# Loads, zeroes, row copies and the last routing of an attention stage put in another order; an expert stage with tokens on partitions

## What was changed

At the start, SyncE loads image 0 alone, and the other seven images behind the row copies of image 0. TensorE waits for those seven ahead of image 1's centring, not ahead of image 0's turn. For the first group of heads ScalarE issues half of the 20 row copies. GpSimd's first zeroes wait for the loads and no longer for the first convolution. For the last image's routing, the three groups of tiles have a bank each, as before, but no longer wait for one another; VectorE copies the rows into the other buffer with the other flag, and the second scatter reads that one. In the limited experts the second matmul has the hidden values as its stationary side and the weights as its moving side, so that tokens come out on partitions; the transposes, the bank and the two copies for them go, and VectorE adds the bias `b2`, loaded to all partitions, while it moves the result out of two alternating banks.

```diff
@@ -127,7 +127,7 @@
         n = 3 * b + g
         if n == 0:
             pe.wait_ge(self.ready, 4)
-        if g > 0:
+        if g > 0 and b < B - 1:
             pe.wait_ge(self.summed, b * TPI + CUTS[g])
             pe.wait_ge(self.taken, 2 * n)
         for k, t in enumerate(range(CUTS[g], CUTS[g + 1])):
@@ -287,6 +287,13 @@
             self.link(dve, dve.tensor_reduce(self.slot_f[:, j], self.picked[:, :, :], AX.X, ALU.add))
         dve.tensor_copy(self.slot[:, b % 2], self.slot_f[:, :, :]).then_inc(self.slots_ready, 1)
 
+    def copy_last(self, dve):
+        b = B - 1
+        dve.wait_ge(self.sent_again[(b + 1) % 2], 16 * TPI * (B // 2))
+        dve.wait_ge(self.normed, TPI * B)
+        dve.tensor_copy(self.xt[:, (b + 1) % 2, :, 0:C], self.xt[:, b % 2, :, 0:C]).then_inc(self.dest_ready, 1)
+        dve.tensor_scalar(self.xt[:, (b + 1) % 2, :, C], self.token[:, b * TPI:(b + 1) * TPI], -float(TOP), float(EMPTY - 1), ALU.mult, ALU.add).then_inc(self.dest_ready, 1)
+
     def second(self, dve, b):
 
         dve.wait_ge(self.sent[b % 2], 16 * TPI * (b // 2 + 1))
@@ -318,10 +325,10 @@
             pool.wait_ge(self.slots_ready, b + 1)
             pool.wait_ge(self.normed, TPI * (b + 1))
         else:
-            pool.wait_ge(self.dest_ready, b + 1)
+            pool.wait_ge(self.dest_ready, b + 1 if b < B - 1 else B + 1)
         done = (self.sent if j == 0 else self.sent_again)[b % 2]
         for t in range(TPI):
-            pool.indirect_dma_start(self.rows, bass.IndirectOffsetOnAxis(ap=self.slot[:, b % 2, j, t:t + 1], axis=0), self.xt[:, b % 2, t, :], None,
+            pool.indirect_dma_start(self.rows, bass.IndirectOffsetOnAxis(ap=self.slot[:, b % 2, j, t:t + 1], axis=0), self.xt[:, (b + (j if b == B - 1 else 0)) % 2, t, :], None,
                                     bounds_check=self.rows.shape[0] - 1, oob_is_err=False).then_inc(done, 16)
 
     def all_sent(self, pool):
@@ -419,8 +426,7 @@
 
             @block.sync
             def _(sp):
-                for b in range(B):
-                    sp.dma_start(X[:, b * N:(b + 1) * N], d["x"][b]).then_inc(x_in if b else w_in, 16)
+                sp.dma_start(X[:, 0:N], d["x"][0]).then_inc(w_in, 16)
                 for t in rep_in:
                     t.prime(sp)
 
@@ -431,12 +437,15 @@
                         group = HG * b + hg
                         if group >= REPS:
                             conv_done.wait(sp, (group - REPS) // HG, 4 * ((group - REPS) % HG + 1))
-                        for h in range(4):
+                        for h in range(2 if group == 0 else 4):
                             for dx in range(NDX):
                                 sp.dma_start(rep[HD3 * dx:HD3 * (dx + 1), group % REPS, h, :],
                                              pad[SLOT * h + BASE[hg]:SLOT * h + BASE[hg] + HD3, hg, dx:dx + PADLEN]).then_inc(rep_in[hg].sem, 16)
 
-                for b in range(B):
+                copies(0)
+                for b in range(1, B):
+                    sp.dma_start(X[:, b * N:(b + 1) * N], d["x"][b]).then_inc(x_in, 16)
+                for b in range(1, B):
                     copies(b)
                 conv_done.wait(sp, B - 1, 16)
                 for to, of in gated_loads(d, w12, w3):
@@ -450,7 +459,7 @@
 
                 router.number_tokens(pool)
                 first, later = clearing(d["zeros"], scratch[0]), clearing(d["zeros"], *scratch[1:])
-                conv_done.wait(pool, 0, 1)
+                pool.wait_ge(w_in, N_LOADS)
                 for to, of in first:
                     pool.dma_start(to, of).then_inc(cleared, 16)
                 pool.wait_ge(cleared, 16 * len(first))
@@ -624,8 +633,8 @@
                 router.assign2(dve, B - 1)
                 router.assign3(dve, B - 1)
                 router.assign4(dve, B - 1)
+                router.copy_last(dve)
                 router.own(dve)
-                router.second(dve, B - 1)
                 router.own_out(dve, proj_ps)
 
             @block.scalar
@@ -676,6 +685,11 @@
                     act.activation(den[:, j, :], nd_banks[s][j][1][:, :], ACT.Identity, bias=eps[:, 1:2]).then_inc(den_ready.sem, 1)
 
                 front(0, True)
+                pad_ready.wait(act, 0, 5)
+                for h in (2, 3):
+                    for dx in range(NDX):
+                        act.dma_start(rep[HD3 * dx:HD3 * (dx + 1), 0, h, :],
+                                      pad[SLOT * h + BASE[0]:SLOT * h + BASE[0] + HD3, 0, dx:dx + PADLEN]).then_inc(rep_in[0].sem, 16)
 
                 def turn(i, first, last):
                     to_sbuf(i, 0, 0)
@@ -725,6 +739,8 @@
                     t.prime(pe)
 
                 def center_half(b, j, first):
+                    if b == 1:
+                        pe.wait_ge(x_in, 16 * (B - 1))
                     if not first:
                         out_ready.wait(pe, b - 1, j + 1)
                     pe.matmul(norm_banks[j][0][:, :], center[:, :], cols(b, j), start=True, stop=True).then_inc(xc_done.sem, 1)
@@ -886,7 +902,6 @@
                     apply(i, 2, 0, s2, last)
 
                 pe.wait_ge(taps_made, 2)
-                pe.wait_ge(x_in, 16 * (B - 1))
                 for i in range(B):
                     turn(i, i % 2, i == 0, i == B - 1)
                 project(B - 1, 1, 1)
@@ -2082,14 +2097,15 @@
     NPART = 2 * len(PARTS)
     with mem:
         sb = mem.sb
-        w1, w2, bias = sb("w1_e", [P, 2, F1]), sb("w2_e", [P, 2, FC, C]), sb("bias_e", [P, 2, FC + 1])
+        w1, w2, bias = sb("w1_e", [P, 2, F1]), sb("w2_e", [P, 2, FC, C]), sb("bias_e", [P, 2, FC])
+        b2 = sb("b2_e", [P, 2, C])
         xin = sb("xin_e", [P, 2, CAP_TILES, ROW])
         xT = sb("xT_e", [P, 2, HALF])
         hid = sb("hid_e", [P, FC, HALF])
-        yT = sb("yT_e", [P, HALF])
         y = sb("y_e", [P, 2, 4, C])
         dest = sb("dest_e", [P, 2, CAP_TILES], I32)
-        pT, h0, h1, h2, h3, pY, pB = mem.banks("ps_e", 7)
+        pT, h0, h1, h2, h3, pY0, pY1 = mem.banks("ps_e", 7)
+        pY = [pY0, pY1]
         pH = [h0, h1, h2, h3]
 
         def sem(s):
@@ -2099,11 +2115,10 @@
             return Sig(nc, sems, "e_" + s, per)
 
         x_in = [sig(f"x_in{k}", 16) for k in range(2)]
-        w_in = [sig(f"w_in{k}", 48) for k in range(2)]
+        w_in = [sig(f"w_in{k}", 64) for k in range(2)]
         xT_done, xT_ready = sig("xT_done", NPART), sig("xT_ready", NPART)
         h_done, h_ready = sig("h_done", NPART * FC), sig("h_ready", NPART * FC)
-        y_done, yT_ready = sig("y_done", NPART), sig("yT_ready", NPART)
-        b_done, y_ready = sig("b_done", NPART), sig("y_ready", NPART)
+        y_done, y_ready = sig("y_done", NPART), sig("y_ready", NPART)
         dest_ready, y_sent = sig("dest_ready", 2), sig("y_sent", NPART)
         out_sem = [sem(f"y_out{u}") for u in range(2)]
         TURNS = E1 // 2
@@ -2128,11 +2143,12 @@
                 with sp.Fori(0, TURNS) as i:
                     for k in range(2):
 
-                        b_done.wait(sp, i, NP * (k + 1) - NPART)
+                        y_ready.wait(sp, i, NP * (k + 1) - NPART)
                         e = 2 * i + k
                         sp.dma_start(w1[:, k, :], d["moe1_w1"][bass.ds(e, 1)].rearrange("a p n -> p (a n)")).then_inc(w_in[k].sem, 16)
                         sp.dma_start(w2[:, k], d["moe1_w2"][bass.ds(e, 1)].rearrange("a p f c -> p (a f) c")).then_inc(w_in[k].sem, 16)
                         sp.dma_start(bias[:, k, :], d["moe1_b"][bass.ds(e, 1)].rearrange("a p n -> p (a n)")).then_inc(w_in[k].sem, 16)
+                        sp.dma_start(b2[:, k, :], d["moe1_b2"][bass.ds(e, 1)].broadcast_to([P, C])).then_inc(w_in[k].sem, 16)
 
 
                         xT_ready.wait(sp, i, NP * k)
@@ -2140,7 +2156,7 @@
 
             @block.tensor
             def _(pe):
-                for t in (xT_done, h_done, y_done, b_done):
+                for t in (xT_done, h_done, y_done):
                     t.prime(pe)
 
                 def transposes(i, g):
@@ -2155,7 +2171,7 @@
                 with pe.Fori(0, TURNS) as i:
                     for g in range(NPART):
                         k, t0, n = part(g)
-                        w_in[k].wait(pe, i, 48)
+                        w_in[k].wait(pe, i, 64)
                         xT_ready.wait(pe, i, g + 1)
                         for f in range(FC):
                             h_ready.wait(pe, i, FC * g + f + 1 - FC)
@@ -2164,36 +2180,28 @@
                             transposes(i, g + 1)
                         else:
                             transposes(i + 1, 0)
-                        yT_ready.wait(pe, i, g)
-                        for f in range(FC):
-                            h_ready.wait(pe, i, FC * g + f + 1)
-                            last = pe.matmul(pY[:, 0:n * P], w2[:, k, f, :], hid[:, f, 0:n * P], start=(f == 0), stop=(f == FC - 1))
+                        y_ready.wait(pe, i, g - 1)
+                        h_ready.wait(pe, i, FC * (g + 1))
```

(27 more changed lines are left out.)

## The computation

```python
x = x + linear_attention(_ln_c(x))        # 1x1 qkv, depthwise 3x3 and 5x5 convolutions, projection
t = _to_tokens(x)                         # 8 * 1024 tokens of 128
t = t + moe0(_ln_t(t))                    # 16 experts, top 2, every token kept
x = _from_tokens(t, x)
x = x + deformable_conv(_ln_c(x))
t = _to_tokens(x)
t = t + moe1(_ln_t(t))                    # 8 experts, top 1, at most C = 1280 tokens each
...
# moe1:
buf = zeros((E, C, D)).at[idx, pos_safe].set(x, mode='drop')
hmid = relu(einsum('ecd,edf->ecf', buf, w1) + b1[:, None, :])      # 128 -> 512
ybuf = einsum('ecf,efd->ecd', hmid, w2) + b2[:, None, :]           # 512 -> 128
y_tok = ybuf[idx, pos_g] * (prb * kept)[:, None]
```

## The kernel as it stood

| what | value |
|---|---|
| measured time, median of 3 (lowest, highest) | 2118.44 us (2113.5, 2119.49) |
| profiled execution, its span | 2118.85 us, 2117.0 us |
| busy share of PE, DVE, ACT, POOL | 79%, 51%, 35%, 21% |
| mean granted clock of TensorE | 0.902 |
| `X<-in_x` on SyncE's queue | 8 loads of 512.0 KB, median 11.6 us from issue to landing |
| `moe_big<-attention_pad` on SyncE's queue | 640 copies of 114.8 KB |
| `rows<-in_zeros` on GpSimd's queue | 12 of 1225.5 KB, median 13.0 us from issue to landing |
| L2234 POOL, scatter of the limited experts' results | 80, mean 971 ns, 77.7 us busy |

### Its profile

The page is one execution under the profiler, slowest core; times in us unless marked ns, Lnnn a source line. Parts: engine busy times, 40 slices in busy tenths (PEclk is TensorE's granted clock), DMA queues, the critical chain, the costliest instruction groups (busy, mean ns, idle before and its releaser), DMA issues. The chain is left out here.

```text
span 2117.0 us, 44986 instructions
## 1 busy us (share of the span) xinstructions
PE 1675.4 (79%) x16564; PEld 879.9 (42%) x16565; DVE 1075.4 (51%) x2167; ACT 741.8 (35%) x1729; POOL 451.1 (21%) x459
## 2 busy tenths in 40 slices
PE   4799999999999999961899983755888985088843
PEld 2144443434343434330666652632555655044422
DVE  3237474656566564542443335605988928211128
ACT  2022222222231313121343333432877839133323
POOL 0000202020201111112455551200000005534432
PEclk9899999999999999985999995888999996599975
DMA  4836262626262626331222215313011111122213
GB/s 138 302 79 172 63 156 63 151 62 152 62 156 58 157 64 145 78 130 40 64 70 76 69 50 167 87 37 69 23 24 43 24 26 38 41 79 68 71 45 134
DMA packets 115212, 186.91 MB, mean 88 GB/s; under 512 B 21752, under 2 KB 86284, under 8 KB 111970
## 3 DMA queue, kind: packets, MB, share of 16 engines
q1 hardware_dynamic: 97888, 139.60, 26.1%
q0 software_dynamic: 15696, 43.50, 6.1%
q10 hardware_dynamic: 1458, 1.40, 0.2%
HBM read 74.22 MB, written 55.93 MB: 61 GB/s over the span
## 5 line engine op out<-in xcount | busy, mean ns | idle before, releaser
L769 PE MATMUL attention_ps_a<-moe_big,attention_tap 120*32 120x512 f32 x4096 | 452.9, 598 | 17.4 <-DMA moe_big<-attention_pad 17.4
L769 PEld LDWEIGHTS attention_ps_a<-moe_big,attention_tap 120*32 120x32 f32 x4096 | 143.7, 109 | 315.7 <-issue 292.9
L324 POOL DMA_INDIRECT rows<-attention_r_xt,attention_r_slot x128 | 124.7, 974 | 449.1 <-DVE attention_r_slot L288 272.2
L505 DVE TENSOR_SCALAR attention_att<-attention_ps_a,attention_consts 128x512 f32<-128x512 f32 x128 | 103.5, 809 | 199.6 <-PE attention_ps_a L769 196.7
L528 DVE RECIPROCAL attention_rs<-attention_sq 128x512 f32<-128x512 f32 x48 | 160.7, 3349 | 43.3 <-ACT attention_sq L676 42.5
L1456 POOL DMA_INDIRECT results<-gated_y,gated_dest x144 | 139.9, 971 | 153.7 <-ACT gated_y L1397 99.9
L2034 PE MATMUL sample_ps_s<-sample_spread,sample_dist 64*32 64x64 f32 (+1 forms) x6144 | 121.1, 248 | 43.1 <-DVE sample_spread L1941 23.5
L1985 ACT ACTIVATE sample_spread<-sample_dist,sample_own 128x1024 f32<-128x1024 f32 x128 | 140.3, 1155 | 40.2 <-DVE sample_dist L1929 40.1
L1334 PE MATMUL gated_ps_x<-moe_big,gated_xT 128*128 x296 | 142.8, 606 | 8.9 <-issue 5.8
L2034 PEld LDWEIGHTS sample_ps_s<-sample_spread,sample_dist 64*32 64x32 f32 (+1 forms) x6144 | 105.1, 109 | 90.9 <-issue 90.6
L1425 DVE TENSOR_TENSOR gated_hid<-gated_gate,gated_ps_x 128x256 f32<-128x256 f32 x148 | 59.4, 419 | 152.7 <-ACT gated_gate L1392 146.1
(11 more groups left out here) (260 smaller groups left out, 2662.8 us busy)
## 6 DMA issues: line engine op xcount, KB each, us to landing
moe_big<-attention_pad SPq DMA_DIRECT2D x640, 114.8 KB
rows<-in_zeros POOLq DMA_DIRECT2D x12, 1225.5 KB, 13.0
gated_xin<-rows SPq DMA_DIRECT2D x38, 258.0 KB, 2.7
k_yin<-results SPq DMA_DIRECT2D x16, 512.0 KB, 4.5
sample_image<-xrows SPq DMA_DIRECT2D x32, 256.0 KB, 4.6
moe_big<-in_moe_w SPq DMA_DIRECT2D x3, 2048.0 KB
limited_xin_e<-rows SPq DMA_DIRECT2D x9, 645.0 KB, 4.5
X<-in_x SPq DMA_DIRECT2D x8, 512.0 KB, 11.6
```

The costliest lines, as they stand in the source:

```text
L324: pool.indirect_dma_start(self.rows, bass.IndirectOffsetOnAxis(ap=self.slot[:, b % 2, j, t:t + 1], axis=0), self.xt[:, b % 2, t, :], None, ...
L505: dve.tensor_scalar(att[:, slot_of(odd, s), hg, j * HALF:(j + 1) * HALF], cv[j][:, :], bias[:, s, hg:hg + 1], floor[:, hg:hg + 1], ALU.add ...
L769: last = pe.matmul(rows16(cv[j][SLOT * h:SLOT * (h + 1), :]), taps[s - 1][:, 4 * hg + h, dy, :], src[:, :, 0:W], start=(dy == 0), stop=(dy ...
```

## Forecast, written ahead of the run

A different thing was taken to set the time in each of three places, among them late image loads and GpSimd's scatters. Start 3, last routing 6 and limited experts 3 sum to 12 us off 2118.4: 2107 us, range 2097 to 2116.

## On the chip

Faster: a run takes 0.92% less time than it did.

The changed kernel takes 2098.36 us (median of 4, 2095.18 to 2100.02) against 2117.86 us (median of 4, 2113.5 to 2119.49): 0.9908 of the time before, 95% interval 0.989 to 0.9925, or 19.5 us less. Forecast were 2107 us and 12 us off, so the total came near; but where the time went is not where the forecast had it.

| stretch | before, us | after, us | difference |
|---|---|---|---|
| start to the first matmul of the last image's routing (L134) | 940.22 | 943.95 | +3.73 |
| from there to the first load of the gated experts | 52.87 | 46.31 | -6.56 |
| from there to the first load of the limited experts | 855.13 | 854.78 | -0.35 |
| limited experts, to the first load of the last combination | 204.90 | 187.98 | -16.92 |
| last combination, to the end | 63.88 | 63.78 | -0.10 |

The account below looks back on a forecast made before the run.

Parts of the forecast that it names:

- GpSimd's scatters pace this stage: Limited experts: GpSimd waits 3.30 us for landing after each part; only lateness up to 0.5 us is won, 3 us.
- the images are there at about 101 us: Start: seven images land behind 70 row copies, about when TensorE wants them (100.79 us); 3 us won.
- the lower clock as a way to end slower: Start: images 20 us late, lower clock after idling, experts' stage giving nothing: about 2124 us; chance of slower 0.05.
- the last routing, 6 us: Last image's routing: own banks give about 4.3 us, the second scatter no longer waiting 2 us; 6 us together.

## Looking back

### Why the time fell by 19.5 us, and where the forecast of 12 us was right and wrong

**The main cause is TensorE's hand-off in the limited experts.** With that part of the change alone the kernel took 2102.31 us against 2118.82 us, 16.5 us of the 19.5 us. Per expert the stage went from 22.71 to 20.45 us. Before, each of the 24 parts ended in a chain on TensorE's own path: it waited up to 0.9 us for VectorE to move the result (19.3 us in the stage), and then ran two or four transposes, 0.27 to 0.68 us per part until the next part's first matmul. Both are gone. Given back are 7.2 us of new waits for ScalarE's hidden values, since the second matmul now needs all four blocks of hidden values at once, and some 0.2 us per part: with the hidden values as the stationary side the second matmul of a part of four tiles is 32 instructions of 128 columns and takes 3.84 us; before, it was 8 of 512 columns and 3.60 us.

**Step that failed: "GpSimd's scatters pace this stage".** The forecast read that GpSimd waits 3.30 us for a landing after each part, with the next result already there or 0.5 us late, and allowed 3 us for that lateness; the stage gave 16.5 us. With the scatters cut from ten to three per expert in the old kernel, the other results left out, GpSimd's busy time over six experts fell from 58.31 to 17.41 us, and those experts took 136.21 us against 136.24 us. GpSimd did not pace them. Two signs stood in the trace of the old kernel. The first is who released the first scatter of each of the 24 parts: sixteen times ScalarE's result, and only eight times a landing.

```profile
POOL results L2234 <- ACT limited_y_e L2192: 83.4, 16, 26.6
...
POOL results L2234 <- DMA results<-limited_y_e,limited_dest_e: 25.0, 8, 3.6
```

The second is that the landing wait was no constant: 3.30 to 3.62 us while loads for the next expert were under way, 2.24 and 2.26 us when no expert was left to load. The Trainium skill, "DMA: Bandwidth & Descriptors", section "Latency and other measured facts", says that access to HBM is what most of a transfer's fixed cost consists of, and that a lighter load makes it smaller; the trace agrees in direction, by 1.0 to 1.4 us. GpSimd was not far behind, though: in the changed kernel fifteen of the 24 first scatters are released by a landing, and still TensorE waits between parts for ScalarE alone.

**Step that failed: "the images are there at about 101 us".** The forecast let the seven late images run behind 70 row copies, had them arrive just where TensorE had centred image 1 before, at 100.79 us, and counted as gain the wait for copies behind that centring, 3 us. (Its own terms, 88 and 11.6 us, add up to just under 100 us, and its sum of 12 us to 2106 us; neither matters.) That wait was 3.55 us in the old kernel's trace (0.6 to 2.1 us in three more traces with the old start), and it is gone. But the images were usable at 106.90 us, 6.1 us later than the old centring. The term that was too small is the 70 copies: they took 64.86 us and not 59 us. Most of them took 0.71 us to issue, but from 49.3 to 61.4 us five took 12.15 us. Such a run of slow copies stands in all six traces, those of both kernels and of the four experiments, and each begins 34 to 38 us after GpSimd issued its first zeroes. In the old kernel it began at 97.3 us, behind the first 70 copies, which took 56.87 us. The change moved the zeroes 52 us forward, and the slow copies came to lie ahead of the images; the forecast had counted the move only as a gain. That the zeroes make these copies slow is the likely reading; no run moved the zeroes alone.

The second loss is the clock. The convolutions ahead of the centring started earlier and waited 5.1 us for copies, before 13.8 us, so TensorE came to the centring at 87.3 us and waited 19.58 us. In the wait the granted clock fell, to 0.50 over the next 3.8 us, which is 1.2 of 2.4 GHz, and the centring took 3.78 us, before 1.88 us at 1.00. The forecast named the lower clock as a way to end slower, but had no term for it. So a forecast gain of 3 us became a loss: 6.1 us by the images and 1.9 us by the clock, against the 3.55 us won. The third group of heads started at 110.61 us; in the old kernel it started at 106.22 us, and at 101.76 to 104.12 us in the three experiments that kept its start. With all images loaded first again in the changed kernel it started at 99.03 us, and the kernel took 2089.47 us, 9 to 11 us less than the full change. What the new start as a whole costs against the old one is not settled: 2 us by what the two other parts leave of the total, 4 to 9 us by the traces, as the old starts differ by 4.5 us among themselves.

**Right: the last routing, 6 us.** The forecast gave 4.3 us to a bank of its own for each group of tiles and 2 us to the copied rows. Own banks let the matmuls run in one stretch (3.98 us) and bring the first scatter 4.4 us forward; the copied rows shorten the wait between the two sets of scatters from 2.34 us to 0.30 us. Alone, this part gave 4.7 us (interval 3.0 to 8.3 us), and its stretch of the trace is 6.4 us shorter; that the stages behind gave any of it back is not shown.

That the total came out within the forecast range is luck: two errors had opposite signs, about 14 us too little for the experts and 5 us or more too much for the start.

### What to carry to other kernels

Before calling an engine the pacer, count who released whom: an engine whose starts are mostly released by the producer is the one that is waiting, however little slack it shows, and a wait measured under traffic is not its floor. The reverse does not hold: in the changed kernel GpSimd mostly waits for its own landings, and still nobody on the path waits for GpSimd. When a change moves transfers forward, ask which other transfers they now run beside; and when it moves a chain of instructions forward, move the time at which each later input is wanted as well, for the wait that opens can cost the clock too. Turning a matmul so that its result comes out in the layout of the next step takes the wait for the copy and the transposes off TensorE's path, for slightly slower matmuls.

### What the runs showed of the hardware that was not expected

- The wait for the landing of a scatter goes with what else moves. Of the waits that a landing ended, in both kernels, those during which SyncE's queue moved at most 6 KB took 2.23 to 2.26 us, those with 130 to 320 KB 2.60 to 3.30 us, and those with over 400 KB 3.30 to 3.93 us, with the same scatters.
- Ten row copies on ScalarE's queue took 7.76 us to issue, and ScalarE did nothing else meanwhile: its next copy of TensorE's result started 7.18 us after it could issue it.
- SyncE's row copies took 0.71 us each to issue at the median, but 1.9 to 2.8 us for four to seven in a row, in all six traces, 34 to 38 us after GpSimd's first zeroes were issued.
- The limited experts' block ends with a DRAIN on GpSimd, and the next stage's first load follows 0.8 us behind its end. It took 6.59 us in the five kernels with 80 scatters in the block, 2.02 us with 24. It does not just grow with their number: behind 64, 128 and 144 scatters in other blocks it took 5.28, 4.81 and 2.67 us. What sets it stays open.
